# A mixture of experts with silu: output matmuls as three 16-bit passes, carried across images, with gates fetched in two parts

## The edit

The hidden rows of an expert are padded from 341 to 352, so that six chunks instead of seven hold two experts; there are still 22. w2 is scaled by 256 and split into two f16 parts in the routing stage (two GpSimd passes and one ScalarE cast over 128x2816). In the silu stage each gated chunk is split into `hh` (ScalarE copy to f16) and `hl` (VectorE, `hg` minus `hh`), two chunks behind, and the output is three f16 matmuls, four chunks behind the hidden layer; the last four chunks of an image are put out among the first ones of the next. The add divides by 256. The gates of a half come in two parts with a semaphore each, and a part is fetched as soon as the image before has used it. Removed and added lines, with names of functions kept:

```diff
@@ -41,8 +41,10 @@
 WARM_UP, WARM_AT = 5, 3
 E = 8
 HID = 341
-CHUNKS = -(-E * HID // C)
+ROOM = 352
+CHUNKS = E * ROOM // C
+W2_SCALE = 2.0 ** 8
...
@@ Weights @@
+        self.whole = [chip.buf(ctx, "w_whole", [C, hi.shape[-1]]) for _, hi, _ in output]
...
+        for whole, (name, _, _) in zip(self.whole, self.output):
+            sp.dma_start(whole[:], self.dram[name]).then_inc(self.loaded, 16)
...
@@ route @@
-                pool.wait_ge(lifted, 1)
+                pool.wait_ge(lifted, 2)
+                pool.wait_ge(weights.loaded, weights.count)
+                for whole in weights.whole:
+                    copy_scaled(nc, whole[:], whole[:], raised).then_inc(out_scaled, 1)
                 for n, (_, hi, lo) in enumerate(weights.split):
                     pool.wait_ge(w_hi, n + 1)
                     nc.gpsimd.tensor_tensor(weights.full[:, n], weights.full[:, n], hi, ALU.subtract).then_inc(w_rest, 1)
                     pool.wait_ge(w_rest, n + 1)
                     copy_scaled(nc, lo, weights.full[:, n], lift).then_inc(w_lo, 1)
+                for n, (whole, (_, hi, lo)) in enumerate(zip(weights.whole, weights.output)):
+                    pool.wait_ge(out_hi, n + 1)
+                    nc.gpsimd.tensor_tensor(lo, whole[:], hi, ALU.subtract).then_inc(out_lo, 1)
                 pool.wait_ge(w_lo, len(weights.split))
+                pool.wait_ge(out_lo, len(weights.output))
...
                 act.wait_ge(weights.loaded, weights.count)
                 for n, (_, hi, _) in enumerate(weights.split):
                     nc.scalar.copy(hi, weights.full[:, n]).then_inc(w_hi, 1)
+                for n, (whole, (_, hi, _)) in enumerate(zip(weights.whole, weights.output)):
+                    act.wait_ge(out_scaled, n + 1)
+                    nc.scalar.copy(hi, whole[:]).then_inc(out_hi, 1)
                 act.wait_ge(chain, 2)
...
 def chunk_experts(c):
-    first, last = c * C // HID, min((c + 1) * C, E * HID) - 1
-    return first, last // HID, (first + 1) * HID - c * C
...
     MIXED = [c for c in range(CHUNKS) if chunk_experts(c)[0] != chunk_experts(c)[1]]
     GB = E + len(MIXED)
-    H_SLOTS, HG_SLOTS, LAG = 2, 4, 2
+    H_SLOTS, HG_SLOTS, PARTS, BEHIND, LAG = 2, 4, 4, 2, 4
+    HALVES = 2
+    FETCH = [[c for c in MIXED if c * HALVES // CHUNKS == part] for part in range(HALVES)]
     PER = 2 * CHUNKS
-    assert PER % HG_SLOTS == 0
+    assert PER % PARTS == 0 and PER % H_SLOTS == 0
...
+        hh, hl = (chip.buf(ctx, n, [C, PARTS, HALF], F16) for n in ("hh", "hl"))
...
                 def store(i, s):
                     at = slice(s * HALF, (s + 1) * HALF)
+                    sp.wait_ge(added, i * 2 + (s + 3))
                     sp.dma_start(out[i].rearrange("c h w -> c (h w)")[:, at], X[:, i, at]).then_inc(stored, 16)
-                def image(i, first):
+                def load_gates(i, s, part):
+                    gates = g_scr[i, :, s * HALF:(s + 1) * HALF]
+                    experts = slice(part * E // HALVES, (part + 1) * E // HALVES)
+                    sp.dma_start(gb[:, s, experts], gates[experts].unsqueeze(0).to_broadcast([C, E // HALVES, HALF])
+                                 ).then_inc(gb_loaded[s][part], 16)
+                    for c in FETCH[part]:
+                        first_e, last_e, row = chunk_experts(c)
+                        for e, rows in ((first_e, slice(0, row)), (last_e, slice(row, C))):
+                            sp.dma_start(gb[rows, s, E + MIXED.index(c)],
+                                         gates[e:e + 1].to_broadcast([rows.stop - rows.start, HALF])
+                                         ).then_inc(gb_loaded[s][part], 16)
-                        gates = g_scr[i, :, s * HALF:(s + 1) * HALF]
-                        sp.wait_ge(added, i * 2 + s + 1)
-                        if not first:
-                            store(i - 1, s)
-                        sp.dma_start(gb[:, s, 0:E], gates.unsqueeze(0).to_broadcast([C, E, HALF])).then_inc(gb_loaded[s], 16)
-                        for n, c in enumerate(MIXED):
-                            first_e, last_e, row = chunk_experts(c)
-                            for e, rows in ((first_e, slice(0, row)), (last_e, slice(row, C))):
-                                sp.dma_start(gb[rows, s, E + n],
-                                             gates[e:e + 1].to_broadcast([rows.stop - rows.start, HALF])
-                                             ).then_inc(gb_loaded[s], 16)
+                for s in range(2):
+                    for part in range(HALVES):
+                        load_gates(0, s, part)
+                with sp.Fori(1, B) as i:
                     for s in range(2):
+                        for part in range(HALVES):
+                            used = s * CHUNKS + (part + 1) * CHUNKS // HALVES
+                            sp.wait_ge(gated, i * PER + (used - PER + H_SLOTS))
+                            load_gates(i, s, part)
+                        store(i - 1, s)
...
+                def output(i, n, back):
+                    s, c = n // CHUNKS, n % CHUNKS
+                    if c == 0:
+                        pe.wait_ge(added, i * 2 + s + 1)
+                    pe.wait_ge(low_part, i * PER + (n - back * PER + HG_SLOTS + 1))
+                    first, last = c == 0, c == CHUNKS - 1
+                    y, part = y_ps[:, s], n % PARTS
+                    nc.tensor.matmul(y, w2h[:, c, :], hh[:, part], start=first, stop=False)
+                    nc.tensor.matmul(y, w2h[:, c, :], hl[:, part], start=False, stop=False)
+                    nc.tensor.matmul(y, w2l[:, c, :], hh[:, part], start=False, stop=last).then_inc(y_steps, 1)
+                def image(i, first):
+                    for n in range(PER):
+                        hidden_layer(i, n)
                         if n >= LAG:
-                            m = n - LAG
-                            s, c = m // CHUNKS, m % CHUNKS
-                            if c == 0:
-                                pe.wait_ge(added, i * 2 + s + 1)
-                            pe.wait_ge(gated, i * PER + m + H_SLOTS + 1)
-                            nc.tensor.matmul(y_ps[:, s], w2[:, c, :], hg[:, m % HG_SLOTS], start=(c == 0),
-                                             stop=(c == CHUNKS - 1)).then_inc(y_steps, 1)
-                with pe.Fori(0, B) as i:
-                    image(i)
+                            output(i, n - LAG, 0)
+                        elif not first:
+                            output(i, PER + n - LAG, 1)
+                image(0, True)
+                with pe.Fori(1, B) as i:
+                    image(i, False)
+                for n in range(PER - LAG, PER):
+                    output(B - 1, n, 0)
...
+                def gated_high(i, n, back):
+                    act.wait_ge(gated, i * PER + (n - back * PER + H_SLOTS + 1))
+                    act.wait_ge(y_steps, i * PER + (n - back * PER + 1))
+                    nc.scalar.copy(hh[:, n % PARTS], hg[:, n % HG_SLOTS]).then_inc(high_part, 1)
+                def image(i, first, last):
                     for n in range(PER):
                         act.wait_ge(h_ready, i * PER + n + 1)
                         nc.scalar.activation(s1[:, n % H_SLOTS], h_ps[:, n % H_SLOTS, 0], ACT.Silu).then_inc(silu_done, 1)
+                        if n >= BEHIND:
+                            gated_high(i, n - BEHIND, 0)
+                        elif not first:
+                            gated_high(i, PER + n - BEHIND, 1)
...
+                def gated_low(i, n, back):
+                    v.wait_ge(high_part, i * PER + (n - back * PER + 1))
+                    nc.vector.tensor_tensor(hl[:, n % PARTS], hg[:, n % HG_SLOTS], hh[:, n % PARTS],
+                                            ALU.subtract).then_inc(low_part, 1)
+                def add(i, s):
+                    at = X[:, i, s * HALF:(s + 1) * HALF]
+                    nc.vector.scalar_tensor_tensor(at, y_ps[:, s], 1 / W2_SCALE, at, ALU.mult, ALU.add).then_inc(added, 1)
+                def image(i, first, last):
                     for n in range(PER):
                         v.wait_ge(silu_done, i * PER + n + 1)
                         v.wait_ge(gated, i * PER + n + 1)
                         nc.vector.tensor_tensor(u[:, n % H_SLOTS], h_ps[:, n % H_SLOTS, 1], s1[:, n % H_SLOTS],
                                                 ALU.mult).then_inc(hidden, 1)
+                        if n >= BEHIND:
+                            gated_low(i, n - BEHIND, 0)
+                        elif not first:
+                            gated_low(i, PER + n - BEHIND, 1)
                         if n == CHUNKS // 2:
                             low(i, 1)
                         if n == CHUNKS // 2 + CHUNKS and not last:
                             low(i + 1, 0)
+                        if n == LAG + 1 and not first:
+                            v.wait_ge(y_steps, i * PER + PARTS)
```

(131 more changed lines are left out.)

## The program it belongs to

```python
def _L3_ffn_ref(x, router_w, w1, w2, w3):      # t = t + this(layer norm of t)
    flat = x.reshape(-1, C)
    probs = jax.nn.softmax(flat @ router_w.T, axis=-1)
    topk_probs, topk_idx = jax.lax.top_k(probs, 2)
    ...
    gates = jnp.einsum('nk,nke->ne', topk_probs, onehot)
    h1 = jnp.einsum('nc,ehc->neh', flat, w1)   # 8 experts, 341 hidden rows each
    h3 = jnp.einsum('nc,ehc->neh', flat, w3)
    h = jax.nn.silu(h1) * h3
    y = jnp.einsum('neh,ech->nec', h, w2)
    return jnp.einsum('ne,nec->nc', gates, y)
```

## The kernel as it stood

| what | value |
|---|---|
| time, median of 3 runs | 4029.73 us (4028.17 to 4032.12) |
| profiled execution, span | 4026.0 us |
| the silu stage in it | 3195.7 to 4026.0 us; first output matmul at 3242.8, last one at 4021.6 |
| 3243 to 4022 us: busy TensorE, GpSimd, VectorE, ScalarE | 762, 449, 261, 232 us of 779, granted clock 1.00 |
| VectorE `u` from PSUM, 128x512 | 692 ns, 352 times |
| VectorE `xl` (SBUF minus SBUF), 128x512 | 692 ns, 16 times, right behind a `u` |
| GpSimd `hg` in the silu stage, 128x512 | 1283 ns, 352 times |
| ScalarE silu 128x512; cast of 128x512 to f16 | 597 ns; 610 ns |
| routing: GpSimd subtract, scaled copy, 128x2816 | 5734 ns and 5206 ns, each twice; ScalarE cast 2534 ns |
| gates of a half at the start of the stage | issue from 3195.9, first `hg` at 3241.4 |

### One profiled run, no edit

The page is one execution under the profiler, slowest core; times in us unless marked ns, Lnnn a source line. Parts: engine busy times, 40 slices in busy tenths (PEclk is TensorE's granted clock), DMA queues, the critical chain, the costliest instruction groups (busy, mean ns, idle before and its releaser), DMA issues. The chain is left out here.

```text
span 4026.0 us, 66483 instructions
## 1 busy us (share of the span) xinstructions
PE 3440.5 (85%) x24463; PEld 1530.3 (38%) x24463; DVE 2489.7 (62%) x4082; ACT 1927.2 (48%) x2321; POOL 860.5 (21%) x866
## 2 busy tenths in 40 slices
PE   6997887647599999999999998789878479999999
PEld 4664555424322222222222221633567334444444
DVE  3227767465489999998999995344486323333333
ACT  1214667512147777777777777334323223233322
POOL 0001333300000000000000000034200245555555
PEclk9997778778779999999999999789989589999999
DMA  4444555400500000000000000044101122222221
GB/s 144 125 126 103 115 118 119 88 1 2 180 18 16 21 21 21 22 20 21 15 26 21 16 21 6 17 138 150 53 0 43 33 81 85 84 87 85 84 84 47
DMA packets 137544, 247.17 MB, mean 61 GB/s; under 512 B 34808, under 2 KB 47264, under 8 KB 136800
## 3 DMA queue, kind: packets, MB, share of 16 engines
q1 hardware_dynamic: 137312, 243.98, 21.8%
HBM read 171.55 MB, written 56.62 MB: 57 GB/s over the span
## 5 line engine op out<-in xcount | busy, mean ns | idle before, releaser
L1073 DVE TENSOR_REDUCE mxv<-mx_ps 128x1 f32<-128x512 f32 x2048 | 1276.9, 683 | 88.8 <-PE mx_ps L932 70.6
L1048 ACT ACTIVATE PT<-st_ps 128x1024 f32<-128x1024 f32 x1024 | 997.1, 1022 | 297.3 <-PE st_ps L945 297.1
L932 PE MATMUL mx_ps<-KS,QS 24*128 24x512 f16 x2048 | 613.3, 394 | 114.0 <-DVE mxv L1073 96.6
L1921 DVE TENSOR_TENSOR u<-h_ps,s 128x512 f32<-128x512 f32 x352 | 243.5, 692 | 541.6 <-ACT s L1899 494.6
L959 PE MATMUL o_ps<-PT,VA 128*32 128x512 f32 x4096 | 550.0, 609 | 0.5 <-ACT PT L1048 0.5
L1951 POOL TENSOR_TENSOR hg<-u,gb 128x512 f32<-128x512 f32 x352 | 450.9, 1283 | 394.1 <-DVE u L1921 297.4
L1899 ACT ACTIVATE s<-h_ps 128x512 f32<-128x512 f32 x352 | 210.2, 597 | 587.3 <-PE h_ps L1875 587.3
L1883 PE MATMUL y_ps<-hg,m_w 128*128 128x512 f32 x704 | 361.4, 597 | 55.2 <-POOL hg L1951 55.1
L945 PE MATMUL st_ps<-QS,KS 26*128 26x512 f16 x2048 | 400.4, 387 | 9.2 <-ACT TX L1038 8.5
L667 DVE TENSOR_REDUCE mxv<-mx_ps 128x4 f32<-128x512 f32 x512 | 319.7, 683 | 118.3 <-PE mx_ps L542 113.8
L945 PEld LDWEIGHTS st_ps<-QS,KS 26*128 26x128 f16 x2048 | 96.5, 91 | 558.2 <-issue 479.7
(11 more groups left out here) (228 smaller groups left out, 4173.1 us busy)
## 6 DMA issues: line engine op xcount, KB each, us to landing
gb<-g SPq DMA_DIRECT2D x64, 512.0 KB, 3.7
gb<-g SPq DMA_DIRECT2D x16, 2048.0 KB
QK<-qk SPq DMA_DIRECT2D x128, 192.0 KB
qk<-hl SPq DMA_DIRECT2D x80, 256.0 KB, 3.3
RB<-d SPq DMA_DIRECT2D x48, 256.0 KB, 3.5
qk<-hl SPq DMA_DIRECT2D x64, 128.0 KB, 3.2
v<-vs SPq DMA_DIRECT2D x32, 256.0 KB
VS<-v SPq DMA_DIRECT2D x32, 256.0 KB, 3.1
```

The costliest lines, as they stand in the source:

```text
L932: nc.tensor.matmul(mx_ps[:, use % 3, :], rows(QS, g // 2, j, STACK)[:, t * C:(t + 1) * C], rows(KS, g // 2, j, STACK)[:, half * HALF:(half ...
L1048: nc.scalar.activation(PT[:, n % 2, 2 * a:2 * a + 2], st_ps[:, a], ACT.Exp, scale=1.0 / SHIFT ** 2).then_inc(st_free[a], 1)
L1073: nc.vector.tensor_reduce(mxv[:, g % 2, j, t, half:half + 1], mx_ps[:, slot], AX.X, ALU.max).then_inc(mx_free, 1)
```

## Expected

TensorE was taken to bound the silu stage before and, with little to spare, after. Chunks -75, ends of images -16, start -24, routing and tail +7 sum to -108 us: 3922 us predicted, range 3898 to 3960.

## Measured

New time over old: 0.9693, so faster.

| | before | after |
|---|---|---|
| time, median of 4 runs on one chip | 4030.93 us | 3903.39 us |
| span of the profiled execution | 4026.0 us | 3900.8 us |
| silu stage: first issue of gates | 3195.87 | 3201.30 |
| first product of GpSimd in it | 3241.42 | 3211.25 |
| from that product to the end | 784.6 us | 689.6 us |

The ratio is 0.9693, with a 95% interval of 0.9676 to 0.9710. The medians differ by 127.5 us, where 108 were forecast. The time lies inside the range of the forecast, near its lower end. The last three rows of the table split the 125.2 us of the spans: the stage starts 5.4 us later, the first product comes 35.6 us sooner after that start (9.95 instead of 45.55 us), and from there on 95.0 us are saved.

A forecast was written before the change was run, and what follows sets the result against it.

The forecast's parts named there:

- less work on TensorE: Silu stage: three f16 output matmuls replace one f32, chunk 2.15 to 1.94 us, about 75 us saved over 352 chunks.
- The collision of VectorE and GpSimd: Each silu chunk: hl reads two SBUF operands, GpSimd's product grows from 1.26 to 1.77 us, about 1.86 with hand-over, under TensorE's 1.94.
- the hand-over: Silu chunk: time added to GpSimd's product of about 1.77 us, giving about 1.86 us per chunk.
- The danger: Silu chunk: hl always late, waits for GpSimd's whole product; 2.58 us per chunk, 150 us more, about 4146 us; slower 0.06.
- The start of the stage: Silu stage start: first part of the gates is 1.84 MB instead of 3.93, so it comes about 24 us earlier.
- The ends of images: Ends of halves and images in the silu stage: carrying last chunks over and fetching gates early removes some 16 of 21 us.
- the tail: End of the kernel: grows by about 2 us.
- The routing stage: Routing stage: another GpSimd subtraction of about 5.7 us holds VectorE about 5 us longer.

## Review

### Why the forecast held, and which of its terms were mis-sized

**The main cause: less work on TensorE, which bounds the stage.** The forecast took the chunk of 128 hidden rows from 2.15 to 1.94 us, since three f16 matmuls at 0.215 us stand in for one f32 matmul at 0.86. The changed kernel shows 1.94 us; over 352 chunks that is about 74 us of the 125 by which the profiled executions differ. With the f32 matmul put back and the rest of the change kept, the last stage was 70.3 us longer and the kernel took 3974.7 us instead of 3903.4 us. With one of the three matmuls left out, the chunk fell by one matmul again, to 1.72 us, and the kernel took 3839.0 us. So TensorE alone sets the time of a chunk in the changed kernel (busy for 678.4 of 680 us).

**The collision of VectorE and GpSimd: right in kind, wrong in size.** The forecast said that the new subtraction, with both operands in SBUF, and GpSimd's product would hold each other up, that the pair would need about 1.86 us per chunk, and that this stays just under TensorE's 1.94. The product did grow, from 1.27 to 1.65 us (1.77 was forecast), and it cost nothing. But 1.86 was too much: with one of the three output matmuls left out, the pair kept up with TensorE's 1.72 us per chunk, and 22 products in a row took 1.70 each. Both terms of the estimate were too large. The product took 1.65 us (1.68 on average with one matmul less) and not 1.77, which came from another stage, and the hand-over that was added to it, 0.09, was hardly there: 0.02 between products that follow one another. The danger, that the subtraction comes late each time and waits for a whole product, did not come about in the steady state: in the changed kernel it starts right behind VectorE's product, ahead of GpSimd. One late operation, the subtraction that splits the layer's input (`xl`), shows what it would have been, in the changed kernel's timeline:

```profile
3403.57 0.68 DVE L1974 TENSOR_TENSOR hl<-hg,hh 128x512 f16<-128x512 f32 x1
3403.73 1.65 POOL L2024 TENSOR_TENSOR hg<-u,gb 128x512 f32<-128x512 f32 x1 [0.30 <-DVE u L1985]
3404.17 1.76 DVE L1968 TENSOR_TENSOR xl<-XN,xh 128x512 f16<-128x512 f16 x1
```

The first subtraction began 0.16 us ahead of GpSimd and took its 0.68; GpSimd paid with 1.65. The second one came while GpSimd was at work and took 1.76, ending 0.55 us after GpSimd did. The Trainium skill, SBUF — State Buffer, section Who interferes with whom, says that VectorE and GpSimd share one pair of SBUF ports under an exclusive lock, that a VectorE instruction with two SBUF inputs contends with a GpSimd instruction that reads SBUF, and that the order of issue decides which of them blocks. This trace agrees: the same two engines show both outcomes within one microsecond.

**The start of the stage: the step that failed.** The forecast held that the first part of the gates would come 24 us earlier, because 1.84 MB instead of 3.93 MB are asked for and a fetch takes time by its bytes. It came 35.6 us earlier (9.95 instead of 45.55 us after the first issue). Bytes were not what the fetch before was paying for: with the expert's rows padded from 341 to 352 and nothing else changed, 3.67 MB, only 7% fewer, landed in 16.6 us instead of 45.6, and the kernel took 3990.8 instead of 4030.2 us. In the changed kernel with 341 rows the first part took 27.8 us instead of 9.95, and the kernel 3917.4 us. So padding alone brings 28.9 us, the changed kernel without padding 17.7, and both together the 35.6. What differs is how many partitions a transfer covers. 341 rows cut the tiles of two experts into 43 and 85, 127 and 1, 41 and 87, 83 and 45 partitions and the like. The DMA rate then sat at about 25 GB/s in many slices, at a mean share of the 16 DMA engines of 0.07, about one sixteenth, and in the kernel before the issuing of 14 transfers took 33.8 us. 352 rows cut them into 32, 64 and 96. The mean share was then 0.98 at 259 GB/s, and issuing 12 transfers took 8.0 us. The Trainium skill, DMA: Bandwidth & Descriptors, section Why a DMA increments its semaphore by 16 and not by 1, says that a transfer is spread over the largest number of DMA engines, at most 16, that divides the sizes of the slowest dimension on both sides. By that rule 43, 127, 41 and 83 partitions leave one engine, and 32, 64 and 96 leave 16; the shares of 0.07 and 0.98 agree with it. A transfer of one engine was not run on its own.

**The ends of images: also mis-sized.** The forecast counted 16 us back at the ends of images and halves and 2 lost in the tail, so 14 net; after the first product 95.0 us were saved, of which 74 are the chunk, so that 21 are left. Padding the rows alone saved 8.8 us there (784.6 to 775.8 us from the first product to the end), and GpSimd's 31 us of waits for gates after the first one were gone. The changed kernel with the f32 output put back took 760.8 us for the same stretch, so carrying the last chunks into the next image and fetching in parts gave another 15.0. That makes 23.8 where 16 were forecast. The 16-bit output on top gave 71.2 us (760.8 to 689.6) and not 74; the forecast had set 2 for a longer tail, and where the 2.8 went was not followed.

**The routing stage: right in kind, its size shown only in part.** VectorE was held 4.5 us longer by the added GpSimd subtraction; 5 were forecast. The last stage started 5.4 us later in the profiled executions, but that start moves by more in code that is the same (3201.3 us in the changed kernel, 3212.2 us with one output matmul left out), so that only the 4.5 are shown.

**The sum.** Forecast: -75 for the chunk, -24 for the start, -14 for the ends, +5 for routing, together -108. Profiled: -74, -35.6, -21 and +5.4, together -125. The mechanism that carries most of the gain was sized well. The 17 us by which the profiles exceed the forecast come from two terms around it that missed the same way, 11.6 at the start and 7 at the ends, and the larger of them, the start, had the wrong reason.

What stays open: how much of the 15.0 us belongs to carrying chunks across images and how much to fetching in parts was not separated.

### What to carry to other kernels

Where TensorE is busy throughout, count its time per unit of work by the step between starts; three f16 matmuls at 0.65 us beat one f32 matmul at 0.86, as long as the engines that make the parts have room. Before sizing a fetch by bytes, look at the DMA share and the partition counts of its transfers: here 11 rows of padding per expert were worth about 38 us in a kernel that did the same work otherwise. When two engines hold each other up, take a duration that contains the wait as the whole cost and add no hand-over to it (1.65 to 1.68 us a product here, 1.70 from one to the next), and ask which of the two starts first.

### What the runs showed of the hardware that was not expected

- A few transfers with partition counts such as 43, 127, 41 and 83 set the time of a whole fetch: 3.93 MB took 45.6 us with 341 rows, 3.67 MB took 16.6 us with 352. In stretches of such fetches the rate was 25 to 26 GB/s at a mean share of the 16 engines of 0.07.
- The issuing engine was held up too: SP needed 33.8 us for 14 issues with 341 rows and 8.0 us for 12 with 352.
- A VectorE subtraction of 0.68 us that started 0.16 us ahead of GpSimd lengthened GpSimd's product by only 0.39 us (median 1.265 to 1.651); the other way round, VectorE was held until GpSimd's product ended (1.76 us).
- In the changed kernel the pair settled by itself with the subtraction first. With one output matmul left out, at 1.72 us per chunk, each of the two waited for the other (the subtraction took 1.07 to 1.11 us, the product 1.68).
